# Between the stages of a fused decoder: which engine sets up the semaphores, and which queue issues the constant weights

### Which function is being tuned?

```python
    x = _layernorm(x + _L0_attn_ref(x, ...))              # mamba block, then its own gated MLP
    x = _layernorm(x + _L0_xattn_ref(x, ctx_1024, ctx_1024, pos_BxS2, ...))   # 16 heads of 8, rotary, causal
    x = _layernorm(x + _L0_ffn_ref(x, ...))               # attention, then shared MLP and 8 experts, top 2
    x = _layernorm(x + _L1_attn_ref(x, ...))              # 16 query heads of 64, 4 key heads
    x = _layernorm(x + _L1_xattn_ref(x, ctx_1024, mask_Bx1xSxS2_ff1, ...))    # 16 heads of 8, mask
    x = _layernorm(x + _L1_ffn_ref(x, ...))               # top 2 of 4 encoder layers for each batch
```

### What was edited?

In every stage the increments that set the semaphores to 1 go to five engines by turns (GpSimd, SyncE, ScalarE, VectorE, TensorE), where GpSimd made all. In seven stages (x0, f0, x1, ea, mx, mj, gq) the DMAs of the constant weights are issued by ScalarE, at the head of its program, where SyncE issued them ahead of its loads of tokens.

```diff
@@ class Stage
         self.nc, self.mem, self.name, self.handles = nc, mem, name, []
+        self.engines = [nc.gpsimd, nc.sync, nc.scalar, nc.vector, nc.tensor]
         mem.callback(self.end)
...
     def semaphore(self, name):
         sem = self.nc.alloc_semaphore(name=f"{self.name}_{name}")
+        self.engines[len(self.handles) % 5].sem_inc(sem, 1)
         self.handles.append(sem)
-        self.nc.gpsimd.sem_inc(sem, 1)
         return sem
@@ attention8; the same in moe_experts, moe_join and gqa
             @block.sync
             def _(sp):
-                for dst, src in loads:
-                    sp.dma_start(dst, src).then_inc(w_loaded.sem, 16)
-
...
             @block.scalar
             def _(act):
+                for dst, src in loads:
+                    act.dma_start(dst, src).then_inc(w_loaded.sem, 16)
+
```

### What does the profiler show before the change?

One profiled execution on the slowest core, in us unless ns is written; L12 is line 12 of the kernel. 1 busy time (PEld: TensorE's weight loads), 2 busy tenths in 40 slices (PEclk: granted clock), 3 DMA queues, 4 the chain that ended last, 5 costly groups with the idle time before them and its releaser, 6 DMA issues. The chain is left out here.

```text
span 6765.1 us, 148097 instructions
## 1 busy us (share of the span) xinstructions
PE 4948.8 (73%) x49380; PEld 2831.3 (42%) x49380; DVE 5218.7 (77%) x9423; ACT 3364.1 (50%) x4743; POOL 3159.4 (47%) x2904
## 2 busy tenths in 40 slices
PE   4777777777777776587775965899966647877890
PEld 1222222222222223365555543666645545666440
DVE  3999999999999997498886334677759947888344
ACT  3555555555655554355662210444446626777440
POOL 5433333333333422366652655555533317988443
PEclk8888888888888888699897986899978868999995
DMA  1111111111111112221112552000001112222343
GB/s 41 39 39 46 40 40 42 43 39 40 46 39 39 43 40 63 59 60 41 43 37 68 143 115 84 15 17 18 14 25 32 32 36 71 73 73 75 115 138 102
DMA packets 620376, 366.38 MB, mean 54 GB/s; under 512 B 67337, under 2 KB 601292, under 8 KB 619852
## 3 DMA queue, kind: packets, MB, share of 16 engines
q1 hardware_dynamic: 600524, 335.54, 17.8%
q0 software_dynamic: 11648, 21.26, 1.5%
q10 hardware_dynamic: 7680, 3.15, 0.2%
HBM read 204.83 MB, written 66.85 MB: 40 GB/s over the span
## 5 line engine op out<-in xcount | busy, mean ns | idle before, releaser
L1363 ACT ACTIVATE mb_dA<-ps,mb_a_neg 128x1024 f32<-128x1024 f32 x1008 | 1122.5, 1114 | 768.9 <-PE ps L1133 684.7
L1707 DVE TENSOR_TENSOR mb_m<-mb_dA,ps 128x512 f32<-128x512 f32 x2016 | 1284.6, 677 | 29.3 <-PE ps L1148 17.5
L1715 DVE TENSOR_TENSOR ps<-mb_m,ps 128x512 f32<-128x512 f32 x1984 | 1272.8, 685 | 42.3 <-PE ps L1148 42.1
L1148 PE MATMUL ps<-mb_ur,mb_bl 64*128 64x256 bf16 x4032 | 452.6, 308 | 495.3 <-DVE mb_m L1707 487.8
L1160 PE MATMUL ps<-mb_m,mb_cz 128*32 128x256 f32 x8064 | 745.5, 446 | 3.7 <-DVE mb_m L1707 2.6
L1148 PEld LDWEIGHTS ps<-mb_ur,mb_bl 64*128 64x128 bf16 x4032 | 122.3, 98 | 1044.5 <-DVE mb_m L1707 982.6
L1133 PE MATMUL ps<-mb_ur,mb_sel 64*128 64x256 bf16 x4032 | 455.3, 310 | 121.9 <-ACT mb_dA L1363 96.0
L677 POOL TENSOR_TENSOR x_p<-x_p,x_rec 128x2048 f32<-128x2048 f32 x64 | 231.7, 3620 | 212.2 <-DVE x_rec L838 212.1
L1133 PEld LDWEIGHTS ps<-mb_ur,mb_sel 64*128 64x128 bf16 x4032 | 154.6, 103 | 418.1 <-ACT mb_dA L1363 265.8
L1160 PEld LDWEIGHTS ps<-mb_m,mb_cz 128*32 128x32 f32 x8064 | 169.2, 115 | 269.9 <-issue 226.7
L1614 POOL TENSOR_TENSOR mb_ys<-mb_ys,mb_cbu 128x256 f32<-128x256 f32 x64 | 46.6, 728 | 487.3 <-ACT mb_ys L1444 487.3
(11 more groups left out here) (494 smaller groups left out, 13041.2 us busy)
## 6 DMA issues: line engine op xcount, KB each, us to landing
mb_ur<-mb_pc SPq DMA_DIRECT2D x768, 64.0 KB
mb_bl<-mb_pc SPq DMA_DIRECT2D x576, 64.0 KB
ef_w<-in_ef_w SPq DMA_DIRECT2D x35, 514.5 KB
mx_w<-in_mx_w SPq DMA_DIRECT2D x39, 384.0 KB
moe_made<-mx_y SPq DMA_DIRECT2D x39, 256.0 KB
ea_wqk<-in_ea_wqk SPq DMA_DIRECT2D x70, 129.0 KB
ea_wvo<-in_ea_wvo SPq DMA_DIRECT2D x70, 128.5 KB
ea_x<-hidden SPq DMA_DIRECT2D x280, 32.0 KB, 2.0
```

The lines of the kernel that those rows point to most:

```text
L1148: mm = nc.tensor.matmul(ps[:, UB + 2 * (t % 2) + g, 256 * pl:256 * pl + 256], bl[k, j % 2, tl, 128 * pl:128 * pl + 128], ur[k, j % 2, tl], ...
L1363: nc.scalar.activation(dA[:, t % RING].rearrange("p (g n) -> p g n", g=2), ps[:, DT:DT + 2, :], ACT.Exp, scale=a_neg[:, 0:1]).then_inc(dA_ ...
L1707: nc.vector.tensor_tensor(m[:, t % RING, half], dA[:, t % RING, half], ps[:, UB + 2 * ((t - 1) % 2) + g, :], ALU.mult).then_inc(m_ready.se ...
L1715: nc.vector.tensor_tensor(u, m[:, t % RING, 512 * g:512 * g + 512], u, ALU.add).then_inc(h_ready.sem, 1)
```

### How fast was the old version?

| what | value |
|---|---|
| time, median of 3 runs | 6723.25 us (6720.93 to 6724.89) |
| span of the profiled execution | 6765.1 us |
| VectorE (DVE) busy | 5218.7 us, 77% |
| TensorE (PE) busy | 4948.8 us, 73% |
| ScalarE (ACT) busy | 3364.1 us, 50% |
| GpSimd (POOL) busy | 3159.4 us, 47% |
| DMA queue q1: packets, MB, share of the 16 engines | 600524, 335.54, 17.8% |
| DMA queue q10: packets, MB, share of the 16 engines | 7680, 3.15, 0.2% |

### What did the forecast say?

The prediction took GpSimd's serial increments at the barriers, where all engines wait, to lie on the path. It took off 29 us for them and 5 us for the weights: 6723 - 29 - 5 = 6689 us, range 6677 to 6702 us.

### Did it help?

New time over old: 0.9979, so close to no change.

| what | value |
|---|---|
| time after, median of 14 runs | 6709.73 us (6701.15 to 6717.72) |
| time before on the same chips, median of 14 runs | 6723.18 us (6717.38 to 6728.40) |
| ratio after / before | 0.9979, 95% interval 0.9971 to 0.9987 |
| span of the profiled execution after | 6710.6 us |

What follows compares the result with a forecast made beforehand.

Steps and rivals of the forecast that it cites:

- the increments are serial time on the critical path, 83 ns each: Barriers of 14 stages: all engines wait for GpSimd's increments; 70 ahead of x1 take 5.8 us, about 83 ns each.
- The size of that term: Barriers, whole program: increments dealt to five engines by turns were taken to save 29 us.
- all engines as quick as GpSimd: Barriers: if every engine matched GpSimd's increment time, 8 us would stay and 34 us would go.
- The dearer case: Barriers: TensorE or ScalarE may need 150 ns per increment; the longest share is then 15 us and 27 us go.
- its 42 us for the serial increments: Barriers, whole program: about 510 semaphores at 83 ns each, all raised by GpSimd, cost 42 us.
- its 15 us for TensorE's share: Barriers: the longest engine's share of the increments, if TensorE or ScalarE needs 150 ns for one.
- the weights, moved to a second queue, bring 5 us: Stage heads: gains in x1, x0, f0, mx, mj and ea, less 1 us lost in gq, sum to 5 us.
- in x1 (attention) the tokens were the last thing waited for: Head of x1: tokens issued behind the weights held TensorE; two queues save 1.1 us, and about as much in x0.
- in f0 (attention behind a norm) the norm would run while the weights are in flight: Head of f0: the norm ran behind late tokens; now it runs while weights are in flight, 2.6 us less.
- gq would lose 1 us and that mx, mj and ea (experts, their join, the experts' attention) would gain 1 us together: gq's last constant shares its transfer with token loads; in mx, mj, ea two or three issues leave SyncE's queue.
- The strongest way to no gain: One engine needs five times GpSimd's 83 ns and gq's constants arrive 4 us later; end at about 6725 us.
- The second mechanism: In gq, constants arrive 4 us later through shared transfers; second part of the strongest way to no gain.

### Why was the prediction wrong?

The outcome has two causes of opposite sign. The main one is that the increments now run on five engines at once: alone, this took 23.1 us off the time (6698.01 us against 6721.10 us), and the idle time between stages fell from 45.9 to 21.2 us in the trace. The other is that constants and tokens are now loaded side by side at the head of a stage: with the constants on ScalarE's queue alone, the kernel was slower, 6727.72 us against 6721.10 us, ratio 1.0016. The two differences add up to 6707 us by the medians and to 6713 us by the ratios; both changes together took 6709.73 us, between the two.

- **That the increments are serial time on the critical path, 83 ns each: right, with a step a little too high.** The median step on GpSimd is 78 ns (5.7 us for the 70 ahead of x1 hold one step of 413 ns). With the turns alone the time between stages fell by 24.7 us and all stages together by 0.8 us.
- **The size of that term: 29 us forecast, 24.9 us in the trace of the full change.** The forecast put two cases: all engines as quick as GpSimd (34 us), or 150 ns on the dearest (27 us), and took a value between. TensorE needs 151 ns, twice GpSimd's step, so its fifth sets nearly every barrier. With 520 increments, 520 / 5 x 151 ns = 15.7 us is what remains of 520 x 78 ns = 40.6 us: 24.9 us less, just what was measured. The dearer case was the right one; its 42 us for the serial increments was too much, and its 15 us for TensorE's share a little too small. With 24.9 us in place of 29 us the forecast would have been 6693 us, still inside its range of 6677 to 6702 us; this term alone did not make it miss.
- **That the weights, moved to a second queue, bring 5 us: wrong, and this is the step that failed.** Moved alone, they made the kernel 6.6 us slower by the medians. Except in gq (grouped attention), the forecast took the weights to land as early as before and looked only at the issue time saved for the tokens. But the first matrix work needs both, and with SyncE free at once, it filled the DMA engines with four slots of tokens, of which TensorE needs the first only. In the attention stage x0, the tokens of that first slot were there 3.2 us after the barrier. The rest kept the DMA engines busy: 1.12 MB of tokens against 0.34 MB of weights moved in the last 6.8 us in which the weights were awaited. The last weight landed 14.7 us after the barrier where it had been 10.2 us, and TensorE began 4.4 us later. With the weights on the same queue and the token loads held until they were in, the last weight landed at 10.0 us again. Most of the delay is the slower landing; ScalarE's issuing itself took 8.7 us beside SyncE's and 8.0 us alone. Before the change, the order in SyncE's single queue had been a priority: weights first. The Trainium skill says in the page "DMA: Bandwidth & Descriptors", section "Issuing engines are not separate DMA queues", that DMAs started by different engines run on the same 16 DMA engines and interleave, and that issuing from several only saves the time to issue them. These traces agree with the first: both queues moved data in those same 6.8 us, and the DMA group that was awaited lost by it.
- **That in x1 (attention) the tokens were the last thing waited for, so 1.1 us would go, and about as much in x0: half right.** The tokens did come first (in x1 3.5 us after the barrier), but the weights came 1.1 us later there, at 8.9 us, and TensorE began 9.27 us after the barrier where it had been 8.93 and 8.29 us in two unchanged traces. x0 lost 4.4 us at its start.
- **That in f0 (attention behind a norm) the norm would run while the weights are in flight, 2.6 us less: wrong.** In these stages VectorE and GpSimd wait for all weights too, not only TensorE and ScalarE, and VectorE does so ahead of its first period. The releaser of its first statistics changed from the tokens to the norm's weight, and the normed tokens came 9.56 us after the barrier, not 8.40 us. That wait was in the source all along.
- **That gq would lose 1 us and that mx, mj and ea (experts, their join, the experts' attention) would gain 1 us together: partly right.** TensorE began 1.9 us later in gq and 2.9 us later in mj; ea began 0.7 us earlier. mj made its delay good: it took 200.4 us with and without the change. So did gq with the weights alone: 805.6 us, as unchanged.
- **The strongest way to no gain** had named one engine that needs five times GpSimd's step (the dearest needs twice), and constants delayed by shared transfers, in gq alone and by 4 us. The second mechanism was the true one, but it was priced in the wrong stage: x0 suffered most, with sixteen constant loads against gq's eight and 512 KB of tokens to a slot against 256 KB. Its sum was off as well: with 4 us lost in gq and the other small gains kept, it would end at about 6721 us, not 6725 us.

How much of the loss each stage carries is known in part only, from one trace of each kernel. With the weights alone, x0 took 4.2 us more than in the second unchanged trace (408.0 us), of the 6.6 us by the medians. In the full change x0 took 6.3 us more, and this is not all the weights' doing. ScalarE's large activation (x_p, once in a period, which is one of the 32 passes of the stage's loop) came 4.4 us late in the first period of x0, counted from the barrier, but only 2.4 us late in the fourth: the loop had made up part of the late start. Then, in the fifth period, ScalarE stood idle for 3.7 us, with no releaser:

```profile
2889.36 1.91 ACT L600 ACTIVATE x_p<-x_p 128x2048 f32<-128x2048 f32 x1 [3.67 <-issue]
```

That period began 6.0 us late. In the same trace a transfer of instructions of 16 KB was on its way between 2887 and 2889 us, and ended 0.7 us ahead of that start:

```profile
q8 instruction: 1, 0.02, 3.1%
```

That ScalarE waited for its code is argued from this nearness, not tested, and the nearness is weak: x0 has more than a dozen such transfers in each of the six traces, and only this trace has such an idle stretch ahead of x_p behind the first period. The Trainium skill, page "Advanced Engine Details and Errata", section "ISA Cache", gives a line of 16 KB, or 256 instructions, which agrees with the transfer's size. So the cause of these 3.7 us is open, and so is whether the change brings them in every execution.

gq took 811.3 us after, at a mean granted clock of 0.91 of full speed, against 805.6 us at 0.92 unchanged. But it took 805.6 us at 0.92 with the weights alone, 811.6 us at 0.91 with the weights moved and the tokens held, and 816.2 us at 0.90 in the first trace of the unchanged kernel. So these 5.7 us go with the granted clock of the execution, and whether the change moves it is open.

### What carries over to other kernels?

Serial setup by one engine between two barriers is pure time, and spreading it pays; but the dearest engine sets the barrier, so weigh the shares by each engine's cost per instruction (here TensorE 151 ns, SyncE 59 ns) rather than deal them out evenly. As an estimate from the five measured steps (not run), shares by speed would leave 8.4 us of increments in the whole program, where the even fifths leave 15.7 us. Before a load is moved to a second queue, ask what is awaited last: if loads that the first work does not need are set free by the move, they can hold up the loads that it does need, as here in x0; the priority that the single queue gave is gone, and the start comes later. And a single trace can differ from the median by tens of microseconds in stages that the change does not touch, so two spans are compared only after the times, or after a second trace of the same kernel.

### What did the runs show of the hardware that was not expected?

- One semaphore increment costs an engine's queue 59 ns (SyncE), 68 (ScalarE), 78 (GpSimd), 93 (VectorE) or 151 ns (TensorE), though the recorded length of the instruction is 17 to 51 ns.
- A 128 KB load that landed 2.0 to 2.4 us after its issue with no token load issued ahead of it took 6.0 and 7.3 us beside the token loads from the other queue.
- Issuing a 64 KB load took ScalarE 0.45 us while SyncE issued none, and up to 1.1 us (x1, after) while it did.
- One execution of the unchanged kernel spent 270.3 us in mx, 210.2 us in mj and 816.2 us in gq, another 246.5, 200.4 and 805.6 us. The cause is open.
